# Sums of the probabilities in rows of one 128x128 tile, and new slots

### What does this kernel compute?

```python
sx = einsum('bsh,ndh->bnsd', x, hl_w) + hl_b          # 4 heads of 32
q = einsum('bnsd,neod->bneso', sx, wq)                # 4 experts a head
k = einsum('bnsd,nod->bnso', sx, wk); v = einsum('bnsd,nod->bnso', sx, wv)
scores = einsum('bnesd,bntd->bnest', q, k) * d ** 0.5 + causal
att = softmax(scores, axis=-1)                        # needs, for each (e, s), the sum of the exponentials
out = einsum('bnest,bntd->bnesd', att, v)
gs = softmax(einsum(out, gate_w) + gate_b); mixed = einsum(out, gs)   # then two layernorms and a small FFN
```

### What was edited?

The ones matrix becomes four matrices `picks[:, c, :]` of 128 x 32, each zero but for column c. With them the sums of query chunk c of expert e go to row 32e + c, and all land in one 128 x 128 tile. Every product has 128 columns, and all of one expert accumulate in the same place: 28 products a head (4 first, 12 over `psum`, 12 over blocks 2 and 3) in place of 16. The copy takes 128 columns and one transpose is left of four. The tables of the slots are all replaced.

```diff
-MAX_SLOT = [0, 1, 4, 4, 7, 8, 8, 10, 10, 14, 15]
+MAX_SLOT = [0, 2, 4, 4, 5, 8, 10, 10, 10, 14, 15]
...
-CHUNK_SLOT = [0, 1, 2, 2, 5, 6, 8, 8, 10, 15, 15]
+CHUNK_SLOT = [0, 0, 2, 2, 5, 5, 7, 9, 11, 14, 15]
...
+REST = (2, 3)
...
-    ("mT", 0, 0, 1), ("q", 0, 1, 0), ("nat0", 0, 2, 1), ("L", 0, 6, 0), ("nat1", 0, 6, 1), ("LT", 0, 8, 1),
...
+    ("mT", 0, 0, 1), ("q", 0, 1, 0), ("nat0", 0, 2, 1), ("nat1", 0, 4, 1), ("L", 0, 6, 0), ("LT", 0, 8, 1),
...
-V_SLOT, OM_SLOT = 1, 0
+V_SLOT, OM_SLOT = 3, 0
...
-        ones = sb("ones", [P, D])
+        picks = sb("picks", [P, C, D])
...
-        Lsb = sb("Lsb", [P, S])
+        Lsb = sb("Lsb", [P, P])
...
-            pool.memset(ones[:], 1.0)
+            pool.memset(picks[:], 0.0)
...
+            for c in range(C):
+                pool.memset(picks[:, c, c:c + 1], 1.0)
...
-                        for e in range(NE):
-                            nc.tensor.matmul(dst[D * e:D * e + D, 0:P], ones[:], PT[:, n % 2, e * S:e * S + P],
-                                             start=True, stop=True)
-                        pe.wait_ge(added, (b * 4 + n + 1) * ADD_PARTS)
-                        for e in range(NE):
-                            nc.tensor.matmul(dst[D * e:D * e + D, P:S], ones[:], psum[:, e, :], start=True, stop=False)
-                        for t in range(2, C):
-                            w = S - P * t
+                        todo = [(0, "first")] + [(c, "sum") for c in range(1, C)] + [(c, t) for t in REST for c in range(t, C)]
+                        for i, (c, what) in enumerate(todo):
+                            if i == 1:
+                                pe.wait_ge(added, (b * 4 + n + 1) * ADD_PARTS)
                             for e in range(NE):
-                                a = PT_OFF[t] + e * w
-                                mm = nc.tensor.matmul(dst[D * e:D * e + D, P * t:S], ones[:], PT[:, n % 2, a:a + w],
-                                                      start=False, stop=(t == C - 1))
+                                if what == "first":
+                                    src = PT[:, n % 2, e * S:e * S + P]
+                                elif what == "sum":
+                                    src = psum[:, e, P * c - P:P * c]
+                                else:
+                                    a = PT_OFF[what] + e * (S - P * what) + P * (c - what)
+                                    src = PT[:, n % 2, a:a + P]
+                                mm = nc.tensor.matmul(dst[D * e:D * e + D, 0:P], picks[:, c, :], src, start=(i == 0),
+                                                      stop=(i == len(todo) - 1))
                         mm.then_inc(full, 1)
...
-                        transposes(dst, Lsb[:].rearrange("p (c s) -> p c s", c=C), full)
+                        nc.tensor.transpose(dst[:, 0:P], Lsb[:], ident[:]).then_inc(full, 1)
...
-                        nc.scalar.copy(Lsb[:], src).then_inc(free, 1)
+                        nc.scalar.copy(Lsb[:], src[:, 0:P]).then_inc(free, 1)
...
-                        nc.vector.reciprocal(rL[:, n], src.rearrange("p (c e r) -> p c e r", c=C, e=NE)[:, :, :, 0]
+                        nc.vector.reciprocal(rL[:, n], src[:, 0:P].rearrange("p (e r) -> p r e", e=NE)[:, 0:C, :]
```

More of the change, by code:

```diff
@@ L49 @@
 MAX_TILES = [
-    (2, 0, 1), (2, 3, 1), (3, 1, 1), (1, 2, 2), (2, 2, 1), (2, 1, 1), (1, 0, 2), (3, 2, 1), (3, 0, 1), (3, 3, 1),
-    (0, 0, 4),
+    (2, 3, 1), (2, 2, 1), (3, 0, 1), (0, 0, 4), (2, 0, 1), (3, 3, 1), (1, 0, 2), (3, 1, 1), (1, 2, 2), (2, 1, 1),
+    (3, 2, 1),
 ]
-MAX_SLOT = [0, 1, 4, 4, 7, 8, 8, 10, 10, 14, 15]
+MAX_SLOT = [0, 2, 4, 4, 5, 8, 10, 10, 10, 14, 15]
 TILES = len(MAX_TILES)
 CHUNKS = [(0, e, 1) for e in range(4)] + [(1, e, 1) for e in range(4)] + [(2, 0, 2), (2, 2, 2), (3, 0, 4)]
-CHUNK_SLOT = [0, 1, 2, 2, 5, 6, 8, 8, 10, 15, 15]
+CHUNK_SLOT = [0, 0, 2, 2, 5, 5, 7, 9, 11, 14, 15]
 PT_OFF = [0, 2048, 3584, 4608]
@@ L62 @@
 AV_SLOT = [6, 13, 15, 15]
+REST = (2, 3)
 ADD_SLOT, ADD_PARTS = 9, 2
 USES = [
[6 rows of a table removed]
[6 rows of a table added]
     ("L", 3, 9, 1), ("foT", 3, 9, 0), ("foT_b", 3, 9, 1), ("fg", 3, 10, 0), ("v", 3, 10, 0), ("LT", 3, 11, 1),
-    ("sxn", 3, 14, 0), ("fg_b", 3, 15, 0),
+    ("fg_b", 3, 12, 0), ("sxn", 3, 13, 0),
 ]
 PLACE_AT = (0, 3)
-V_SLOT, OM_SLOT = 1, 0
+V_SLOT, OM_SLOT = 3, 0
 VECTOR_AT = {
[3 rows of a table removed]
[3 rows of a table added]
     "head": (3, 9), "head2": (3, 9), "out": (3, 15),
@@ L88 @@
 SCALAR_AT = {
-    "xn": (0, 4), "xn2": (1, 8), "adj": (0, 10), "lex": (3, 2), "sq": (0, 10), "sq2": (2, 3), "fex": (3, 9),
+    "xn": (0, 5), "xn2": (1, 10), "adj": (0, 13), "lex": (3, 0), "sq": (0, 13), "sq2": (2, 5), "fex": (3, 9),
 }
 POOL_AT = {
-    "rs": (0, 0), "rs2": (1, 2), "mix0": (3, 3), "mix1": (3, 5), "mix2": (3, 7), "mix3": (3, 15), "trs": (0, 5),
-    "g": (0, 13), "fx": (1, 1), "h1m": (2, 4), "trs2": (2, 6), "g2": (3, 1), "fo": (3, 1), "fmul": (3, 14),
+    "rs": (0, 0), "rs2": (1, 2), "mix0": (3, 4), "mix1": (3, 4), "mix2": (3, 7), "mix3": (3, 15), "trs": (0, 5),
+    "g": (0, 13), "fx": (1, 1), "h1m": (2, 4), "trs2": (2, 7), "g2": (3, 1), "fo": (3, 2), "fmul": (3, 14),
 }
```

### Where does the old version spend its time?

One profiled execution on the slowest core, in us unless ns is written; L12 is line 12 of the kernel. 1 busy time (PEld: TensorE's weight loads), 2 busy tenths in 40 slices (PEclk: granted clock), 3 DMA queues, 4 the chain that ended last, 5 costly groups with the idle time before them and its releaser, 6 DMA issues. The chain is left out here.

```text
span 1236.0 us, 30632 instructions
## 1 busy us (share of the span) xinstructions
PE 1112.2 (90%) x9518; PEld 648.5 (52%) x9584; DVE 899.8 (73%) x2013; ACT 672.0 (54%) x1458; POOL 608.5 (49%) x541
## 2 busy tenths in 40 slices
PE   3689999999999999999999999999999999998722
PEld 2346465555656555555655555565655555554312
DVE  3466666777778778777778877777877878777575
ACT  2345665655656565655656665565656565554411
POOL 2012252556574555556554555657455555647411
PEclk9789999999999999999999999999999999999955
DMA  3252433332413433342332423341343332220000
GB/s 110 81 137 72 114 83 106 81 108 78 115 47 82 116 85 95 85 109 65 95 86 79 113 78 106 77 115 46 82 116 85 95 86 68 80 76 23 1 17 17
DMA packets 81894, 102.37 MB, mean 83 GB/s; under 512 B 11700, under 2 KB 61364, under 8 KB 81844
## 3 DMA queue, kind: packets, MB, share of 16 engines
q1 hardware_dynamic: 81844, 101.72, 30.1%
HBM read 63.41 MB, written 23.07 MB: 70 GB/s over the span
## 5 line engine op out<-in xcount | busy, mean ns | idle before, releaser
L1059 DVE TENSOR_REDUCE mx<-MX 128x1 f32<-128x384 f32 (+3 forms) x704 | 425.8, 636 | 78.9 <-PE MX L700 62.4
L904 ACT ACTIVATE PT<-ST 128x512 f32<-128x512 f32 (+1 forms) x704 | 361.9, 558 | 121.4 <-PE ST L714 120.0
L567 POOL TENSOR_TENSOR psum<-PT 128x768 f32<-128x768 f32 x128 | 232.9, 1841 | 54.6 <-ACT PT L904 44.2
L696 PE MATMUL MX<-KT,QT 96*128 96x384 f16 (+3 forms) x1024 | 237.5, 302 | 11.2 <-DVE mx L1059 6.5
L711 PE MATMUL ST<-QT,KT 98*128 98x512 f16 (+1 forms) x704 | 237.5, 363 | 3.6 <-ACT PT L904 1.1
L629 POOL TENSOR_TENSOR trs<-tvs,mhalf 128x16 f32<-128x16 f32 x30 | 87.1, 2905 | 280.5 <-DVE tvs L1203 280.5
L726 PE MATMUL O<-PT,V 128*32 128x512 f32 (+3 forms) x2048 | 177.8, 442 | 0.9 <-ACT PT L904 0.9
L700 PE MATMUL MX<-maskneg,identb 128*128 128x128 bf16 x702 | 171.7, 245 | 0.0
L696 PEld LDWEIGHTS MX<-KT,QT 96*128 96x128 f16 x1024 | 89.7, 98 | 124.6 <-DVE mx L1059 38.1
L714 PE MATMUL ST<-masknegT,identb 128*128 128x128 bf16 (+1 forms) x640 | 147.6, 231 | 0.0
L711 PEld LDWEIGHTS ST<-QT,KT 98*128 98x128 f16 x704 | 68.7, 98 | 80.8 <-issue 28.6
(11 more groups left out here) (181 smaller groups left out, 1686.3 us busy)
## 6 DMA issues: line engine op xcount, KB each, us to landing
QT<-q_scratch SPq DMA_DIRECT2D x128, 256.0 KB, 4.1
adj_i<-adj SPq DMA_DIRECT2D x16, 1024.0 KB, 7.4
q_scratch<-qhi SPq DMA_DIRECT2D x64, 128.0 KB
q_scratch<-qlo SPq DMA_DIRECT2D x64, 128.0 KB
mrep<-nonzero_scratch SPq DMA_DIRECT2D x64, 128.0 KB
xin<-x SPq DMA_DIRECT2D x16, 256.0 KB, 4.4
x2ring<-x SPq DMA_DIRECT2D x16, 256.0 KB, 4.5
KT<-khi SPq DMA_DIRECT2D x128, 32.0 KB, 3.3
```

Of the source, the lines that this page charges most:

```text
L567: pool.tensor_tensor(psum[:, e0:e0 + ne], first, second, ALU.add).then_inc(added, 1)
L696: nc.tensor.matmul(MX[:, mx_bank(n, pos), i * w:i * w + w], QT[0:96, n, e0 + i, P * c:P * c + P], KT[0:96, n, 0:w], start=(i == 0), stop=F ...
L904: nc.scalar.activation(PT[:, n % 2, a:a + ne * w], ST[:, (11 * n + c) % 2, 0:ne * w], ACT.Exp, scale=SCALE).then_inc(exp_done, 1)
L1059: nc.vector.tensor_reduce(mx[:, n % 2, e0:e0 + ne, c], tile, AX.X, ALU.max).then_inc(mx_free, 1)
```

### How fast was the old version?

| | |
|---|---|
| median of 3 runs | 1240.39 us (1237.93 to 1240.71) |
| profiled execution | 1237.9 us, span 1236.0 us |
| TensorE matmul busy | 1112.2 us, 90% |
| VectorE busy | 899.8 us, 73% |
| ScalarE busy | 672.0 us, 54% |
| GpSimd busy | 608.5 us, 49% |
| mean share of the 16 DMA engines | 30.1% of the span for the main queue |

### What did the forecast say?

TensorE was taken to bound the kernel (58.18 of 60 us busy): 17 to 19 us from the transposes, net of the sums, 1 to 2 from the copy, zero from the slots; 1240 - 20 = 1220 us, range 1207 to 1236.

### What happened to the run time?

The kernel now needs 2.5% less time.

The kernel after takes 1209.78 us (median of 4 runs, 1208.26 to 1210.08) against 1240.55 us before: a ratio of 0.9752, 95% interval 0.9739 to 0.9764, or 30.8 us less. The profiled execution's span went from 1236.0 to 1208.1 us, 27.9 us less; before, the profiled execution was the fastest of the four.

The account below looks back on a forecast made before the run.

Parts of the forecast that it names:

- 28 short products cost as much as 16 long ones: TensorE's sums L: 28 products of 128 columns take 1.68 us a head against 1.65, +0.03 us, no gain and no loss.
- The rival, short passes that don't overlap: Sums L: 56 passes at 0.06 us instead of 0.03, 1.6 us a head more; about 1320 or 1245 us; slower 0.07.
- Three transposes less give 17 to 19 us: TensorE's turning LT: one transpose of four left, 0.32 us a head less, 0.29 net, over some 60 of 64 heads.
- The shorter copy gives 1 to 2 us: ScalarE's copy L to Lsb, 582 ns to about 0.25 us: shorter chain to the transpose may hide some TensorE idle time.
- The new slots give zero on average: Order of the work: another order can gain or lose a few microseconds; taken as zero on average.

### Why was the prediction right, and where its terms were off?

The kernel became faster by 30.8 us (1240.6 to 1209.8), inside the range of 1207 to 1236 us that was given, but 10 us beyond the 1220 that was forecast. The main cause is the one that was forecast: TensorE bounds the steady part, and three of four transposes a head leave it. With the sums in one tile, but the copy kept at 512 columns and all slots as before, the kernel took 1225.4 us, 15.4 us less than the kernel before beside it (1240.9). That is half of the gain. The other half comes from the short copy and the new slots together: the copy shortened in the old slots brings 0.6 us, the new slots with the old sums bring 4.5 us, and both on top of the transposes bring 15.6 us (1225.4 to 1209.8). The forecast had no term for this joint effect of some 10 us; that the time still fell inside the range is owed to the range's width, and so to luck in part.

Point by point:

- *28 short products cost as much as 16 long ones.* Right: 1.67 us a head against 1.65 before (forecast: 1.68). Putting back the long copy and the four transposes, with the short products kept, gave 1234.7 us, and the kernel with the old products in the new slots took 1236.1. The rival, short passes that don't overlap, didn't happen: 56 passes in 1.67 us are 0.030 us each, though one weight load alone lasts 0.110 us in the trace. The Trainium skill says in "TensorEngine Tiling (Array Packing)", section "Tiling Modes", that different tiles can load weights and multiply in parallel; the trace agrees in so far as loads and products overlap here, by these 0.030 us, with four column tiles of 32. That the tiles are the reason no run here shows.
- *Three transposes less give 17 to 19 us.* The mechanism was right, the size somewhat high. One transpose takes 0.13 us instead of 0.43, so 0.30 us a head where 0.32 were forecast, but 15.4 us of the 19 that 64 heads would make arrived in the old slots. There TensorE's waits for VectorE's reduced maxima rose from 0.6 to 7.9 us in 1000 us, more than the 4 us that are missing; that this wait took them is likely, but not shown by a run. With four transposes put back into the kernel after, it took 10.9 us more.
- *The shorter copy gives 1 to 2 us.* This term is near in the old slots and mis-sized in the new ones, because it was priced as a little of the time that TensorE idled before (1.8 us in 60), and not by where the transpose would stand. The duration was forecast well (0.25 us; 0.266 measured), though "by columns" a quarter of 0.582 us would have been 0.15. In the old slots the copy is hidden behind other products and shortening it gives 0.6 us. In the new slots TensorE reaches the transpose before the copy is done: with the copy at its old length there, and all else as after, the kernel took 1219.8 us, 10.0 more, and TensorE's waits for the copy were 11.5 us in 1000 instead of 1.9.
- *The new slots give zero on average.* This is the step that failed: the slots were taken as a term of their own that could be left out of the sum. By themselves they give 4.5 us. With one transpose they give 5.6 us where the copy is long (1225.4 to 1219.8) and 15.1 where it is short (1224.9 to 1209.8). Their price, a transpose close behind the sums, is paid by the long copy (11.7 us of waits in 1000 with the old form) and hardly by the short one (1.9). In return TensorE's waits for the maxima go from 7.9 us to 1.7 and those for another copy of ScalarE's (`nat`) from 7.9 to none. All its listed waits together, in these 1000 us, fall from 31.3 to 19.6 us, 11.7 of the 15.1. The tables were only changed as a whole, so which of their entries does this is open. Nor is the gain a constant: by the traces, the new slots alone take 0.84 us off each graph in the steady part (70.63 to 69.79) and bring the first head's copy 4.6 us later.

The Trainium skill's "Perfetto Trace Analysis", section "Identifying Performance Opportunities", says to optimize the most-contended engine first, and then to find the gaps on that engine and what blocks it there. The trace agrees with both halves: the transposes were on the bounding engine, and the copy, on an engine busy 55% of the span, was worth 10 us since a gap of the bounding engine waited on it. The prediction looked for such gaps in the old slots only, where TensorE has no wait for the copy between 100 and 1100 us, and so gave it 1 to 2 us.

### What carries over to other kernels?

A change that shortens a step between two uses of the bounding engine is worth what that engine waits for the step, and that depends on how much other work the schedule puts between them; read it from the waits at the later use, not from the load of the engine in the middle. When a shorter step comes with a new schedule, don't price the two apart: the shorter step can make a tighter order affordable that with the long one loses much of what it gains. To find such a pair, run each half alone; when the halves don't add up, lengthen the short step again in both schedules. And time one repetition in the steady part beside the whole: here the new slots gain in each graph what they partly lose before the first head.

### What did the runs show that was not expected?

The parts aren't additive. The new sums, with short copy and one transpose, in the old slots give 15.7 us, the new slots alone 4.5, both 30.8. Within the new slots it seems to be the other way round: starting from the long copy and four transposes (1234.7 us), taking off either alone gives 14.9 us (transposes) or 13.9 us (copy), but the second one then gives only 10.0 (copy) or 10.9 (transposes). These differ by 4 us, and the runs of two of the four kernels spread over 6, so the times alone don't show it. The steady parts of the four traces point the same way: 1.01 and 0.93 us a graph for the first step, 0.65 and 0.73 for the second, with one execution each. That the engine has more waits to run into once it is faster would explain the smaller second step; it is seen in the maxima's waits (weight loads waiting for them rose from 5.9 us in 1000 with four transposes to 11.4 with one), but is not shown to be the whole of it.
